# Attention scores on TensorE: each score product streams 100 key columns instead of 38

## The chip, the cores and the metric

The kernel runs on 1 core of one Trainium2 chip. The metric is the device time of one execution in microseconds (us), lower is better; several executions are timed and the median is told. One more execution is run under the hardware profiler, and the profile's rows are of that one.

## The reference

The model takes 16 images of 38 tokens (T = 38, width D = 256, 16 heads of 16) through a patch embedding, a recurrent mixing layer, a feed-forward layer, an attention layer and a layer of experts. The change lies in the attention layer, for which the reference computes, for each image and head:

```
scores = q @ k.T / sqrt(16)                       # 38 x 38
kth    = the 19th largest of each row of scores
keep   = (scores >= kth) & (scores >= thr)
out    = softmax(where(keep, scores, -inf)) @ v
```

## The kernel before

Five compute engines run their own instruction streams and wait for each other by semaphores; the order on each is that of the code.
The attention handles the 16 images one after another as a software pipeline. TensorE's turn k does the scores of image k, the transposes of the probabilities of image k - 2, the products with V of image k - 3 and the transposes of the output of image k - 4:

```
for k in range(B + 4):
    for fn, lag in ((scores, 0), (turn_probs, 2), (values, 3), (turn_out, 4)):
        if 0 <= k - lag < B:
            fn(k - lag, (k - lag) % 2)
    if k == 1:
        project_v()
```

- `scores` (L764) takes the 38 queries of 16 heads of an image, 608 rows, in five tiles of 128 result rows. POOL has written the queries into `qm` with every head's other channels zeroed (`mask_q`, L1635), so that one product of 128 (or 64) contraction rows gives the scores of several heads. There are six products, since the third tile needs both halves of the channels: two of them have 64 contraction rows, four have 128. The weights that TensorE loads are the 128 query rows, what streams past them are the image's 38 key columns of `kT`. The five tiles lie side by side in one PSUM bank (bank 0 or 1 by turns), 38 columns each.
- `copy_scores` (L1057) on ACT copies the 128 x 190 scores to `scS` in SBUF. DVE finds the threshold of every row in `topk` (eight largest, replace, twice, and eight largest again) and makes the mask `keep` of the image before at the head of the next one's turn (`keep_mask`, L1403; the last step of a turn is L1449). ACT takes the exponential, POOL multiplies by the mask (L1643), then prepares the queries of the image after next (L1635), then multiplies by the inverse sums (L1647).
- `turn_probs` (L774) transposes the probabilities, five products with a 128-column identity; `values` (L783) is 16 products of 38 rows and 16 columns, `turn_out` (L790) two small transposes.
- `project_v`, the product for V, is ten products of 256 columns (a helper, L499) after the scores of the first two images. ACT copies its five pieces out (L1070) behind the exponentials of the first image and ahead of the copy of the second image's scores.
- Before the loop, DVE zeroes `qm` (L1393) and ACT writes the queries and keys to `qT` and `kT` (L1048). `qT`, `kT`, `qm` and the other attention buffers are pieces of one SBUF region, `r2`.

Of the kernel before, what the change touches and what calls it, by code (L numbers as in the profile page):

```python
# [11 lines left out]
P = 128  # L12
B = 16
T = 38
# [7 lines left out]
KD = D // P  # L22
# [13 lines left out]
NEG = -3.0e38  # L36
PA, PW, PB, PK, PV, PR = range(6)
NV = 6
HG = 8
CW = D // HG  # L40
ST = 2 * HD * HD
ROW = HG * NV * CW

# [3 lines left out]
ACT = mybir.ActivationFunctionType  # L47
# [21 lines left out]
def past(n, k):  # L69

    return not isinstance(n, int) or n >= k
# [45 lines left out]
def build(nc, a, out):  # L117
    with ExitStack() as ctx:
        def sb(name, shape, dt=F32):
            return ctx.enter_context(nc.sbuf_tensor(name, shape, dt))  # L120

        def sem(name):
            return ctx.enter_context(nc.semaphore(name))
# [6 lines left out]
        def ps(bank, lo, hi, rows=P):  # L130
            return psum[0:rows, bank * 512 + lo:bank * 512 + hi]
# [38 lines left out]
        r2 = sb("r2", [P, 10240])  # L170

        def carve(region, at, *shape):
            n = 1
            for s in shape:
                n *= s
            v = region[:, at:at + n]
            if len(shape) == 1:
                return v
            names = ["x", "y", "z", "w"][:len(shape)]
            return v.rearrange(f"p ({' '.join(names)}) -> p {' '.join(names)}",  # L180
                               **dict(zip(names, shape)))

        pack = carve(r1, 0, NT, HG, NV, CW)
        scan_in = carve(r1, NT * ROW, T * NV * CW)
        EARLY, GU, DN = 4, KD * 2 * F, KF * D
# [21 lines left out]

        hgT, sqT = carve(r2, 0, KH, NP), carve(r2, KH * NP, KH, NP)

        qT, kT = carve(r2, 0, KD, B * T), carve(r2, 1216, KD * B * T)
        qm = carve(r2, 2432, 2, 864)
        without8, without16 = carve(r2, 4160, 5, T), carve(r2, 4350, 5, T)
        ex, keep, pm = carve(r2, 4540, 2, 5, T), carve(r2, 4920, 2, 5, T), carve(r2, 5300, 2, 5, T)
# [3 lines left out]
        scS = carve(r2, 8224, 2, 5, T)  # L218
# [61 lines left out]
        qm_zero, qm_ready, sc_mm, sc_ready, nb_ready, keep_ready, exp_ready, pm_ready, rinv_ready, pn_ready = [  # L280
            sem(n) for n in ("qm_zero", "qm_ready", "sc_mm", "sc_ready", "nb_ready", "keep_ready", "exp_ready",
                             "pm_ready", "rinv_ready", "pn_ready")]
# [51 lines left out]
        def tcol(t, v):  # L334

            return scan_in[:, bass.ds(t * (NV * CW) + v * CW, CW)].rearrange("p (h j) -> p h j", h=2)

# [18 lines left out]
        def _(sp):  # L356
# [36 lines left out]
            def repack(j):  # L393
# [4 lines left out]
                if j == 0:  # L398
                    for t in range(steps):
                        dst = scan_in[:, t * NV * CW:(t + 1) * NV * CW]  # L400
                        src = pack[t * B:(t + 1) * B, j].rearrange("p h v c -> p h (v c)")
# [4 lines left out]
                sp.wait_ge(packed_out, 16 * j)  # L406
                dst = scan_in[:, j * TPT * NV * CW:(j * TPT + steps) * NV * CW]
                sp.dma_start(dst.rearrange("p (t x) -> p t x", t=steps),
                             packed_dram[j * P:j * P + steps * B].rearrange("(t b) (h x) -> (b h) t x", b=B, h=HG))\
                  .then_inc(scan_loaded, 16)  # L410

            def fetch_o(j):
                steps = STEPS[j]
                sp.wait_ge(o_copied, -(-(j * TPT + steps) // GT))
                src = o_scan[:, j * TPT * CW:(j * TPT + steps) * CW].rearrange("p (t c) -> p t c", t=steps)
                sp.dma_start(o_dram[j * P:j * P + steps * B].rearrange("(t b) (h c) -> (b h) t c", b=B, h=HG), src)\
                  .then_inc(o_out, 16)
# [75 lines left out]
        def _(pe):  # L493
            mm = nc.tensor.matmul

            def layer(dst, lhs, rhs, chunks, inc=None):

                for k in range(chunks):
                    ins = mm(dst, lhs(k), rhs(k), start=(k == 0), stop=(k == chunks - 1))  # L499
                return ins  # L500
# [29 lines left out]
            for j in range(NT):  # L530
# [3 lines left out]
                dst = ps(j % 2, 0, D)  # L534
# [145 lines left out]
            for j in range(NT):  # L680
# [3 lines left out]
                for k in range(KD):  # L684
                    ins = nc.tensor.transpose(ps(1 + j % 2, 256 + k * P, 256 + (k + 1) * P),
                                              xn_tok[:, j, k * P:(k + 1) * P], ident[:])
# [13 lines left out]
            for m in range(KH):  # L700
# [5 lines left out]
                if m == 5:  # L706
                    pe.wait_ge(tern_ready, 2)
                    for c, col in ((0, LN2G), (1, LN2B)):
                        ins = layer(ps(6 + c, 0, D, 1), lambda k: pvec[:, col + k:col + k + 1],
                                    lambda k: w2t[:, k], KH)  # L710
# [4 lines left out]
                for lo, hi in ((0, 512), (512, NP)):  # L715
                    ins = layer(psum[:, base + lo:base + hi], lambda k: w1t[:, k, m * P:(m + 1) * P],
                                lambda k: xnT[:, k, B + lo:B + hi], KD)
# [3 lines left out]
            for c in range(2):  # L721
                ins = mm(ps(4, c * D, (c + 1) * D), ones[0:1, :], row2[0:1, c], start=True, stop=True)
# [15 lines left out]
            for w in range(2):  # L738
                for m in range(KD):
# [3 lines left out]
                    for lo, hi in ((0, 512), (512, NP)):  # L743
                        ins = layer(psum[:, base + lo:base + hi], lambda k: wat[:, w, k, m * P:(m + 1) * P],
                                    lambda k: xnT[:, k, B + lo:B + hi], KD)
# [10 lines left out]
            def scores(n, s):  # L756
                pe.wait_ge(qm_ready, n + 1)
                if past(n, 2):
                    pe.wait_ge(sc_ready, n - 1)

                for tile, parts in enumerate((
                        ((0, 0, 64),), ((128, 0, P),), ((256, 0, P), (384, 1, 64)), ((512, 1, P),), ((640, 1, P),))):
                    for i, (at, half, hi) in enumerate(parts):
                        ins = mm(ps(s, tile * T, (tile + 1) * T), qm[0:hi, s, at:at + P],  # L764
                                 kT[0:hi, half * B * T + n * T:half * B * T + (n + 1) * T],
                                 start=(i == 0), stop=(i == len(parts) - 1))
                ins.then_inc(sc_mm, 1)

# [27 lines left out]
# [7 lines that stand above are left out]
            pe.wait_ge(ot_ready, B)  # L803
            for j in range(NT):
                if j >= 2:
                    pe.wait_ge(h_ready, 3 * NT + j - 1)
                dst = ps(2 + j % 2, 0, D)
# [12 lines left out]
            for f in range(KF):  # L820
                if f == 1:

                    pe.wait_ge(oh_ready, 1)
                    for j in range(NT):
                        dst = ps(3, j * NE, (j + 1) * NE)
# [4 lines left out]
                for u in range(2):  # L830
                    n = 2 * f + u
# [5 lines left out]
                    for lo, hi in ((0, 512), (512, NP)):  # L837
                        ins = layer(psum[:, bnk * 512 + lo:bnk * 512 + hi],
                                    lambda k: wsh[:, k, u * F + f * P:u * F + (f + 1) * P],
                                    lambda k: xnT[:, k, B + lo:B + hi], KD)  # L840
# [50 lines left out]
        def _(act):  # L891
            fn = nc.scalar.activation
# [28 lines left out]
            def lora(j):  # L921
# [8 lines left out]
                fn(g_tok[:, j], ps(2 + b, 0, D), ACT.Copy)  # L930
                fn(pack[:, j, :, PR], ps(2 + b, 0, D).rearrange("p (h c) -> p h c", h=HG), ACT.Copy)
                fn(pack[:, j, :, PV], ps(4 + b, 0, D).rearrange("p (h c) -> p h c", h=HG), ACT.Copy)\
# [110 lines left out]
            for w in range(2):  # L1043
                for m in range(KD):
                    base = 2 * (1 + w * KD + m if w * KD + m < 3 else 1) * 512
                    dst = qT[:, m] if w == 0 else kT[:, m * B * T:(m + 1) * B * T]
                    act.wait_ge(q_mm, w * KD + m + 1)
                    fn(dst.rearrange("p (b t) -> p b t", b=B),  # L1048
                       psum[:, base:base + NTOK].rearrange("p (t b) -> p b t", b=B), ACT.Copy).then_inc(q_ready, 1)
            load_table(ACT.Exp)  # L1050

            def copy_scores(n, s):
                act.wait_ge(sc_mm, n + 1)
                if past(n, 2):
                    act.wait_ge(keep_ready, n - 1)
                    act.wait_ge(exp_ready, n - 1)
                fn(scS[:, s].rearrange("p i k -> p (i k)"), ps(s, 0, 5 * T), ACT.Copy).then_inc(sc_ready, 1)  # L1057

            def exps(n, s):
                act.wait_ge(nb_ready, n + 1)  # L1060
# [24 lines left out]
            def copy_oT(n, s):  # L1085
# [6 lines left out]
                ins.then_inc(ot_ready, 1)  # L1092

            pipeline(act, [(copy_scores, 0), (exps, 0), (copy_probs, 2), (copy_o, 3), (copy_oT, 4)], B, 2, 4)

# [9 lines left out]
            for j in range(NT):  # L1106
                ins = fn(xs_tok[:, j], xn_tok[:, j], ACT.Copy, scale=rt5[:, 1, j:j + 1])
# [33 lines left out]
        def _(dve):  # L1141
            v = nc.vector
# [206 lines left out]
            for k in range(KH):  # L1349
                ins = v.tensor_scalar(w2g[:, k, 0:D], w2t[:, k], pvec[:, LN2G + k:LN2G + k + 1], None, ALU.mult)  # L1350
            ins.then_inc(tern_ready, 1)

            for m in range(1, KH):
# [6 lines left out]
                ins = v.tensor_tensor(sqT[:, 0], sqT[:, 0], sqT[:, m], ALU.add)  # L1360
# [29 lines left out]

            dve.wait_ge(l_late, 16 * 5)
            dve.wait_ge(f2_mm, NT)
            v.memset(qm, 0.0).then_inc(qm_zero, 1)  # L1393
            step(v.tensor_scalar(thr[:], thr[:], 0.0, 1.0, ALU.max, ALU.min))
            step(v.tensor_scalar(thr[:], thr[:], 4.0, None, ALU.mult))
# [361 lines left out]
```

## Time and profile before

| | us |
|---|---|
| median of 3 runs | 623.88 (619.01 to 624.91) |
| the profiled execution | 623.58 |
| its span, first to last instruction | 621.7 |
| TensorE (PE) busy in it | 535.9 |
| DVE, POOL, ACT busy | 334.1, 186.9, 132.9 |

The mean granted clock of TensorE over the span is 0.817 of full speed; at any moment it is 1.00 (2.4 GHz) or 0.50 (1.2 GHz). PE is TensorE's matrix products, PEld its weight loads, which run beside them. In rows of a timeline the first number is the start, the second the length of a run of like instructions; a bracket tells how long the engine sat idle before it and what ended that.

### The profile page before, as it was taken

The page shows a single profiled execution, that of the slowest core. Times are in us where ns is not written, and L with a number is a line of the kernel's source. Part 1 is how long each engine was busy: PE and PEld are TensorE (multiplying, and loading weights), DVE is VectorE, ACT ScalarE, POOL GpSimd, SP SyncE. Part 2 cuts the span into 40 slices and gives each one's busy share as a digit, 9 for nine tenths or more (in the row PEclk, how much of TensorE's full clock was granted, in tenths as well). Part 3 has the DMA queues.
Part 4 walks back from the last instruction along what each step waited for, and adds up shares of the span by engine and source line. Part 5 has one row for each costly group of instructions (what it writes and reads, how often), then busy time and mean ns, then how long its engine had stood idle before and what let it go on. Part 6 is the DMA issues. An engine that isn't in the chain of part 4 may idle for free. (4 is left out here: it accounts for less than half of the span.)

```text
span 621.7 us, 8401 instructions
## 1 busy us (share of the span) xinstructions
PE 535.9 (86%) x2718; PEld 395.5 (64%) x2718; DVE 334.1 (54%) x1224; ACT 132.9 (21%) x379; POOL 186.9 (30%) x199
## 2 busy tenths in 40 slices
PE   4973977959959999289997969999999899999996
PEld 3651445736727667155485658888875567998885
DVE  0388987886778775664456267677633241000002
ACT  1122020200201000234311334344340311111210
POOL 0214664564555655620011133233211020000003
PEclk9975997988979999558997865555555589999999
DMA  8905602002012000290006510000000001149853
GB/s 267 367 2 136 202 1 101 2 39 81 0 67 48 9 0 18 81 337 1 0 1 228 186 41 7 7 6 6 8 6 0 0 24 41 33 142 314 297 167 94
DMA packets 36888, 52.34 MB, mean 84 GB/s; under 512 B 9441, under 2 KB 30379, under 8 KB 35860
## 3 DMA queue, kind: packets, MB, share of 16 engines
q1 hardware_dynamic: 36372, 50.55, 24.8%
q0 software_dynamic: 480, 1.31, 0.7%
q8 instruction: 22, 0.36, 0.3%
q14 instruction: 14, 0.11, 0.1%
HBM read 44.05 MB, written 9.90 MB: 87 GB/s over the span
## 5 line engine op out<-in xcount | busy, mean ns | idle before, releaser
L633 PE MATMUL psum<-sr,ident 128*128 128x128 f32 (+1 forms) x320 | 72.7, 385 | 0.5 <-ACT r L966 0.5
L1580 POOL TENSOR_TENSOR sr<-r 128x512 f32<-128x512 f32 x38 | 48.5, 1276 | 80.9 <-DVE r L1271 80.9
L499 PE MATMUL psum<-r 128*128 128x80 f32 (+2 forms) x432 | 69.9, 319 | 0.7 <-ACT r L1036 0.7
L633 PEld LDWEIGHTS psum<-sr,ident 128*128 128x128 f32 x320 | 61.2, 203 | 11.5 <-issue 8.6
L621 PE MATMUL psum<-r,ident 128*128 128x512 f32 x76 | 43.8, 660 | 23.8 <-DVE r L1259 23.7
L499 PEld LDWEIGHTS psum<-r 128*128 128x128 f32 (+1 forms) x432 | 57.0, 182 | 8.0 <-ACT r L1036 1.1
L764 PE MATMUL psum<-r 128*128 128x38 f32 (+1 forms) x192 | 48.0, 397 | 5.5 <-POOL r L1635 4.7
L617 PE MATMUL psum<-r,ident 128*128 128x512 f32 x76 | 43.4, 656 | 9.7 <-POOL r L1569 9.7
L1522 DVE TENSOR_TENSOR r<-r,psum 128x320 f32<-128x320 f32 x16 | 7.8, 488 | 78.7 <-ACT r L1128 78.7
L764 PEld LDWEIGHTS psum<-r 128*128 128x128 f32 (+1 forms) x192 | 43.6, 303 | 10.0 <-POOL r L1635 5.6
L1271 DVE TENSOR_TENSOR r<-r,psum 128x512 f32<-128x512 f32 x38 | 26.1, 687 | 33.0 <-PE psum L621 32.1
L1569 POOL TENSOR_TENSOR r<-r 128x512 f32<-128x512 f32 x38 | 40.8, 1075 | 2.9 <-DMA r<-r 2.9
L783 PEld LDWEIGHTS psum<-r 38*38 38x38 f32 x512 | 35.2, 178 | 6.7 <-issue 6.7
L783 PE MATMUL psum<-r 38*38 38x16 f32 x512 | 36.9, 224 | 0.5 <-ACT xnT L1091 0.5
L1545 POOL TENSOR_TENSOR rstd<-ve,neghalf 128x1 f32<-128x1 f32 x20 | 12.6, 631 | 76.2 <-DVE ve L1185 61.4
L617 PEld LDWEIGHTS psum<-r,ident 128*128 128x128 f32 x76 | 14.8, 207 | 31.6 <-issue 22.3
L621 PEld LDWEIGHTS psum<-r,ident 128*128 128x128 f32 x76 | 15.8, 216 | 28.1 <-DVE r L1259 26.9
L1678 POOL TENSOR_TENSOR cell<-neghalf 128x1 f32<-128x1 f32 x1 | 0.2, 193 | 95.4 <-DMA ys_dram<-r 95.4
L1643 POOL TENSOR_TENSOR r<-r 128x190 f32<-128x190 f32 x16 | 9.4, 585 | 61.6 <-issue 22.8
L1256 DVE TENSOR_TENSOR r<-r,psum 128x512 f32<-128x512 f32 x38 | 26.1, 686 | 1.7
L1265 DVE TENSOR_TENSOR r<-sa,psum 128x512 f32<-128x512 f32 x38 | 26.1, 687 | 1.3
L1259 DVE TENSOR_TENSOR r<-r,psum 128x512 f32<-128x512 f32 x38 | 25.8, 680 | 0.0
(238 smaller groups left out, 912.4 us busy)
## 6 DMA issues: line engine op xcount, KB each, us to landing
r<-in_gate_up SPq DMA_DIRECT2D x8, 1024.0 KB, 6.2
r<-in_down SPq DMA_DIRECT2D x12, 512.0 KB, 7.8
packed_dram<-r SPq DMA_DIRECT2D x4, 768.0 KB, 3.2
r<-packed_dram SPq DMA_DIRECT2D x3, 768.0 KB, 4.9
xs_dram<-in_zero SPq DMA_DIRECT2D x16, 128.0 KB, 2.6
w1t<-in_gate_up SPq DMA_DIRECT2D x2, 1024.0 KB, 5.6
sr<-in_down SPq DMA_DIRECT2D x4, 512.0 KB, 7.5
w2t<-in_gate_up SPq DMA_DIRECT2D x2, 1024.0 KB, 6.8
```

Source lines behind the costliest of these rows:

```text
L499: ins = mm(dst, lhs(k), rhs(k), start=(k == 0), stop=(k == chunks - 1))
L617: mm(ps(x_bank(t), 0, ST), ident[:], kv[t % 2], start=True, stop=False)
L621: mm(ps(x_bank(t), 0, ST), ident[:], decayed[t % 2], start=False, stop=True).then_inc(x_mm, 1)
L633: ins = mm(ps(0, 0, steps * CW), ident[:], src[:, jj], start=(jj == 0), stop=(jj == HD - 1))
L764: ins = mm(ps(s, tile * T, (tile + 1) * T), qm[0:hi, s, at:at + P], kT[0:hi, half * B * T + n * T:half * B * T + (n + 1) * T], start=(i == ...
L783: ins = mm(ps(6 + s, hh * HD, (hh + 1) * HD, T), ptS[0:T, s, hh * T:(hh + 1) * T], vS[0:T, s, hh * HD:(hh + 1) * HD], start=True, stop=True)
L1256: v.tensor_tensor(s4(prod), s4(before), along_i(awb(t, PA)), ALU.mult).then_inc(scan_step, 1)
L1259: v.tensor_tensor(s4(decayed[t % 2]), s4(before), along_i(awb(t, PW)), ALU.mult)\
L1265: v.tensor_tensor(s4(outer), along_j(sa[:].rearrange("p (h i) -> p h i", h=2)), along_i(awb(t, PB)), ALU.mult).then_inc(scan_step, 1)
L1271: v.tensor_tensor(after, outer, ps(x_bank(t), 0, ST), ALU.add).then_inc(s_ready, 1)
L1569: g.tensor_tensor(s4(kv[t % 2]), along_j(tcol(t, PV)), along_i(tcol(t, PK)), ALU.mult)\
L1580: g.tensor_tensor(s4(dst), s4(state[t % 2]), along_i(tcol(t, PR)), ALU.mult).then_inc(sr_ready, 1)
```

## The change

The score products stream 100 columns of the keys, the image's own 38 and the 62 that follow them, so that every tile of scores is 100 columns wide in its PSUM bank (500 of 512 columns) and the last 62 of each are never read. ACT's copy picks the 38 wanted of each tile. `kT` moves to another place in `r2` and gets 62 more columns behind the last image, which DVE zeroes with one more memset. The contraction rows of the six products stay as they were, 64 or 128; each gives 128 result rows.

```diff
--- before.py
+++ after.py
@@ -36,6 +36,7 @@
 NEG = -3.0e38
 PA, PW, PB, PK, PV, PR = range(6)
 NV = 6
+KW = 100
 HG = 8
 CW = D // HG
 ST = 2 * HD * HD
@@ -208,7 +209,7 @@
 
         hgT, sqT = carve(r2, 0, KH, NP), carve(r2, KH * NP, KH, NP)
 
-        qT, kT = carve(r2, 0, KD, B * T), carve(r2, 1216, KD * B * T)
+        qT, kT = carve(r2, 0, KD, B * T), carve(r2, 8608, KD, B * T + KW - T)
         qm = carve(r2, 2432, 2, 864)
         without8, without16 = carve(r2, 4160, 5, T), carve(r2, 4350, 5, T)
         ex, keep, pm = carve(r2, 4540, 2, 5, T), carve(r2, 4920, 2, 5, T), carve(r2, 5300, 2, 5, T)
@@ -761,8 +762,8 @@
                 for tile, parts in enumerate((
                         ((0, 0, 64),), ((128, 0, P),), ((256, 0, P), (384, 1, 64)), ((512, 1, P),), ((640, 1, P),))):
                     for i, (at, half, hi) in enumerate(parts):
-                        ins = mm(ps(s, tile * T, (tile + 1) * T), qm[0:hi, s, at:at + P],
-                                 kT[0:hi, half * B * T + n * T:half * B * T + (n + 1) * T],
+                        ins = mm(ps(s, tile * KW, (tile + 1) * KW), qm[0:hi, s, at:at + P],
+                                 kT[0:hi, half, n * T:n * T + KW],
                                  start=(i == 0), stop=(i == len(parts) - 1))
                 ins.then_inc(sc_mm, 1)
 
@@ -1043,7 +1044,7 @@
             for w in range(2):
                 for m in range(KD):
                     base = 2 * (1 + w * KD + m if w * KD + m < 3 else 1) * 512
-                    dst = qT[:, m] if w == 0 else kT[:, m * B * T:(m + 1) * B * T]
+                    dst = qT[:, m] if w == 0 else kT[:, m, 0:B * T]
                     act.wait_ge(q_mm, w * KD + m + 1)
                     fn(dst.rearrange("p (b t) -> p b t", b=B),
                        psum[:, base:base + NTOK].rearrange("p (t b) -> p b t", b=B), ACT.Copy).then_inc(q_ready, 1)
@@ -1054,7 +1055,8 @@
                 if past(n, 2):
                     act.wait_ge(keep_ready, n - 1)
                     act.wait_ge(exp_ready, n - 1)
-                fn(scS[:, s].rearrange("p i k -> p (i k)"), ps(s, 0, 5 * T), ACT.Copy).then_inc(sc_ready, 1)
+                fn(scS[:, s], ps(s, 0, 5 * KW).rearrange("p (i k) -> p i k", k=KW)[:, :, 0:T], ACT.Copy)\
+                    .then_inc(sc_ready, 1)
 
             def exps(n, s):
                 act.wait_ge(nb_ready, n + 1)
@@ -1390,6 +1392,7 @@
 
             dve.wait_ge(l_late, 16 * 5)
             dve.wait_ge(f2_mm, NT)
+            v.memset(kT[:, :, B * T:B * T + KW - T], 0.0)
             v.memset(qm, 0.0).then_inc(qm_zero, 1)
             step(v.tensor_scalar(thr[:], thr[:], 0.0, 1.0, ALU.max, ALU.min))
             step(v.tensor_scalar(thr[:], thr[:], 4.0, None, ALU.mult))
```

No instruction changes its place. On TensorE, where the attention begins (the names are the tile written and the tiles read, `r` for any piece of `r1` or `r2`; the size is rows by columns of the result), before:

```order
L499 MATMUL psum<-xnT,wat 128x128 x2
L764 MATMUL psum<-r 128x38 x12
L499 MATMUL psum<-wat,xnT 128x256 x10
L764 MATMUL psum<-r 128x38 x6
L774 MATMUL psum<-ident,r 38x128 x5
```

And with the change, where only the width of the score products differs:

```order
L500 MATMUL psum<-xnT,wat 128x128 x2
L765 MATMUL psum<-r 128x100 x12
L500 MATMUL psum<-wat,xnT 128x256 x10
L765 MATMUL psum<-r 128x100 x6
L775 MATMUL psum<-ident,r 38x128 x5
```

On DVE, between the last layer norm ahead of the attention and the preparation of the threshold, before:

```order
L1185 TENSOR_SCALAR ve<-mv 128x1
L1189 TENSOR_SCALAR xn_tok<-h_tok,mv,rstd 128x256 x2
L1393 MEMSET r 128x1728
L1394 TENSOR_SCALAR thr<-thr 128x1
L1395 TENSOR_SCALAR thr<-thr 128x1
```

And with the change, where the memset of 2 x 62 columns comes ahead of the one of `qm`:

```order
L1187 TENSOR_SCALAR ve<-mv 128x1
L1191 TENSOR_SCALAR xn_tok<-h_tok,mv,rstd 128x256 x2
L1395 MEMSET r 128x2x62
L1396 MEMSET r 128x1728
L1397 TENSOR_SCALAR thr<-thr 128x1
```

## Rows read from the trace of the kernel before

**Rows 1.** The page's granted clock in 40 slices, in tenths.

```profile
PEclk9975997988979999558997865555555589999999
```

**Rows 2.** Eight stretches: busy time of each engine, granted clock, DMA.

```profile
core 0: us, PE busy (x) PEld busy (x) DVE busy (x) ACT busy (x) POOL busy (x), PEclk, DMA share, GB/s
260.00:281.00 21.00, 16.14 (x41) 10.27 (x42) 15.03 (x40) 7.22 (x17) 3.15 (x5) 0.50 0.83 300
349.00:353.00 4.00, 3.63 (x24) 3.31 (x25) 1.15 (x13) 2.48 (x6) 0.00 (x0) 0.97 0.04 14
353.00:356.00 3.00, 3.00 (x9) 2.46 (x9) 2.72 (x29) 1.23 (x5) 0.00 (x0) 0.50 0.01 3
356.00:359.00 3.00, 3.00 (x14) 2.37 (x13) 0.00 (x0) 1.15 (x3) 0.00 (x0) 0.97 0.35 120
380.64:387.30 6.66, 6.66 (x53) 5.83 (x53) 4.62 (x42) 2.76 (x12) 2.26 (x3) 0.50 0.03 8
387.30:450.00 62.70, 62.70 (x472) 54.98 (x471) 42.59 (x387) 24.89 (x94) 20.85 (x28) 0.50 0.02 7
465.00:482.00 17.00, 16.48 (x36) 8.93 (x34) 5.70 (x19) 2.50 (x7) 2.50 (x4) 0.50 0.00 0
525.00:550.00 25.00, 25.00 (x193) 22.33 (x192) 2.43 (x5) 4.58 (x14) 0.00 (x0) 1.00 0.10 27
```

**Rows 3.** Timeline of one image in the attention loop.

```profile
380.64 3.20 PE L764 MATMUL psum<-r 64*128 64x38 f32 x12
...
383.64 1.27 PE L774 MATMUL psum<-ident,r 128*38 128x128 f32 x5
...
383.87 0.33 ACT L1057 ACTIVATE r<-psum 128x190 f32<-128x190 f32 x1 [2.55 <-PE psum L764]
...
384.33 0.36 DVE L1403 TENSOR_TENSOR r<-r,cthr 128x190 f32<-128x190 f32 x1 [1.83 <-ACT r L1057]
...
384.83 2.31 PE L783 MATMUL psum<-r 38*38 38x16 f32 x32
...
387.30 3.20 PE L764 MATMUL psum<-r 64*128 64x38 f32 x12
...
388.93 0.17 DVE L1449 TENSOR_TENSOR cthr<-r,thr 128x5 f32<-128x5 f32 x1
```

**Rows 4.** Timeline: products of 128, 256, 512 and 16 columns at clock 0.50.

```profile
260.65 0.69 PE L685 MATMUL psum<-ident,xn_tok 128*128 128x128 f32 x2 [11.99 <-DVE xn_tok L1334]
...
261.81 2.07 PE L499 MATMUL psum<-w,xnT 128*128 128x256 f32 x4 [0.47 <-ACT xnT L1027]
...
336.96 3.78 PE L499 MATMUL psum<-xnT,wat 128*128 128x512 f32 x4 [0.47 <-ACT xnT L916]
...
483.40 1.03 PE L499 MATMUL psum<-wrt,xnT 128*128 128x16 f32 x4 [0.53 <-ACT xnT L916]
```

**Rows 5.** Timeline: DVE's memset and POOL's first masks before the attention.

```profile
336.05 1.50 DVE L1393 MEMSET r<- 128x1728 f32 x1 [0.30 <-issue]
...
345.12 2.38 POOL L1635 TENSOR_TENSOR r<-r,cst 128x608 f32<-128x608 f32 x2 [9.82 <-issue]
```

**Rows 6.** Timeline: the attention's start, scores, V and the third image.

```profile
349.37 3.87 PE L764 MATMUL psum<-r 64*128 64x38 f32 x24 [0.77 <-ACT r L1048]
...
353.04 6.10 PE L499 MATMUL psum<-wat,xnT 128*128 128x256 f32 x20
...
359.18 0.38 ACT L1070 ACTIVATE g_tok<-psum 128x256 f32<-128x256 f32 x1 [0.48 <-PE psum L499]
...
359.81 0.36 DVE L1403 TENSOR_TENSOR r<-r,cthr 128x190 f32<-128x190 f32 x1 [3.93 <-ACT r L1057]
...
362.12 2.55 PE L764 MATMUL psum<-r 64*128 64x38 f32 x12 [2.98 <-POOL r L1635]
```

**Rows 7.** Groups by form of the whole run: count | busy us, mean ns | idle us.

```profile
L499 PE MATMUL psum<-r 128*128 128x80 f32 x256 | 30.0, 276 | 0.0
...
L810 PE MATMUL psum<-brow,ones 1*128 1x256 f32 x10 | 6.1, 710 | 0.0
```

## The prediction

> **What bounds the kernel now.** I read the page's clock line first, then the stretches, then one image of the attention, then the waits ahead of its loop. The clock line [rows 1] holds a long run of 5s in the right half. The table of stretches [rows 2] shows what that is: from 380.64 to 450 us TensorE is busy without a gap (6.66 of 6.66 us, 62.70 of 62.70) at a granted clock of 0.50, which is 1.2 GHz, while DVE is busy 4.62 us of 6.66, ACT 2.76 and POOL 2.26. So in this loop TensorE alone sets the pace, and the others wait for it: ACT's copy of the scores waits 2.55 us for the last score product, and DVE then 1.83 us for that copy [rows 3].
>
> One image takes 6.66 us (380.64 to 387.30), and the starts in [rows 3] cut it up: scores until 383.64 (3.00 us), five transposes until 384.83 (1.19), 32 value records and two small transposes until 387.30 (2.47). Each f32 product of the program is two records here, so the six score products are 12.
>
> **What the extra columns cost.** They add no instruction: 12 records an image, 192 in all, stream 100 columns instead of 38. Whether that costs time is read from three groups at the same 1.2 GHz with the same 128x128 weights [rows 4]. Four records of 512 columns take 3.78 us, four of 256 take 2.07: (3.78 - 2.07) / (4 x 256) = 1.67 ns a column where columns count. Four of 16 columns take 1.03 us. At 1.67 ns the 1.04 us between 16 and 256 would be 156 columns a record, so the other 84 cost nothing: up to about 256 - 156 = 100 columns lie under something else, which is the load of the next 128 columns of weights (the loads in the loop are busy 5.83 us of 6.66 [rows 2]). 38 and 100 are both under that edge, and five transposes of 128 columns in a row take 1.27 us [rows 3], no more a record than the scores' 12 in 3.20. So I take 0 for the steady records.
>
> Four of the 12 records stand next to a change from 64 to 128 contraction rows (the change leaves the row counts alone). No row shows 100 columns at such a place, so I bound them: 0 from below, since more columns cannot make a record shorter at the same clock, and from above 62 x 1.67 = 0.104 us each, 4 x 16 x 0.104 = 6.6 us. I take 0.3 us, near the low end, because the edge in [rows 4] was read from groups that each begin after a wait, the nearest thing to such a place.
>
> **What the other edits cost.** ACT's copy reads the same 190 scores in five pieces; it ends 0.3 us after it starts and is behind 2.55 us of waiting [rows 3], so 0. The added memset of 124 columns stands ahead of one of 1728 columns that takes 1.50 us [rows 5], so at that rate 0.11 us; who waits for the pair is POOL's first mask, which starts only at 345.12, 7.6 us after 337.55, so 0. If that cover were gone it would cost its 0.11 us once. The keys' new place moves no instruction.
>
> **What the columns may bring.** The change can only gain through the clock. There are two places, and I judge them apart.
>
> The first is the start. Two images' scores (24 records of 38 columns) run from 349.37 [rows 6] at 0.97; then the clock falls, with nothing else done in those 3.6 us, and the product of V begins at 0.50: 9 records in 353 to 356, and after the clock rose again 14 records in 356 to 359 [rows 2]. Unbroken records of 80 columns in the experts' stage keep 1.00 for 25 us and more ([rows 7], 525 to 550 in [rows 2]), so I expect that 24 records of 100 do too. Then the 20 records of V take 20 x 3.00 / 14 = 4.3 us instead of 6.10 [rows 6]: 1.8 us less. All of it is on the path: ACT copies the last piece of V at 359.18 when TensorE has made it, only then copies the second image's scores, DVE waits 3.93 us for that, then POOL masks, and TensorE waits 2.98 us for POOL at 362.12 [rows 6]. So the whole loop begins 1.8 us sooner.
>
> The second is the loop. Here I compare the loop to be with stretches that are denser and stayed at 0.50. 260 to 281 us alternates transposes of 128 columns with four records of 256 [rows 4], busy 16.14 of 21 us; 465 to 482 us is busy 16.48 of 17, but 10 of its 36 records have one contraction row [rows 7]; both at 0.50 throughout. What came before the rise at 356 us was an unbroken run of 256 columns on 128 rows [rows 2, 6]. The loop with 100 columns has 3.00 us of dense records in 6.66, a third of them on 64 rows, then transposes, then 2.47 us mostly of 16-column records on 38 rows. It looks like the stretches that stayed down, so I forecast 0.50 there and an image of 6.66 us as before.
>
> The Trainium skill, "TensorE: Matmul & The Clock Gate", section "Part 4: PE-mode transpose", says that transposes do not count as busy for the clock the way products do. This trace agrees as far as it goes (260 to 281 us stays at 0.50 with transposes between the products), and by that rule the loop's 1.19 us of transposes would not help it up either.
>
> **The sum.** The profiled execution took 623.58 us, 1.88 us around its span of 621.7; the median of the three runs is 623.88, 0.3 us above it. 623.58 - 1.8 + 0.3 = 622.1 us. The bounds of this case: if the third and fourth images' scores are also caught at full clock, about 1.5 us more each at most (12 records take 3.00 us here and half of that at 2.4 GHz), 623.6 - 1.8 - 3.0 = 618.8; without the gain at the start and with all 6.6 us of cost, 630.2.
>
> **The rivals.**
>
> The clock rises in the loop. Then the four parts of an image, 6.66 us of TensorE at 1.2 GHz, halve to 3.3, and the next bound is DVE: from its mask at 384.33 to its last threshold at 388.93 + 0.17 is 4.77 us of steps that follow each other [rows 3]. So an image would save 6.66 - 4.77 = 1.89 us, and the gapless stretch 380.64 to 450 holds 69.4 / 6.66 = 10.4 of them: 19.7 us, 602.4 us. Were it high for half of the images, 612. For it: 45% of the loop's time would now hold 100-column records back to back. Against it: the two stretches above, and that TensorE, once bound by DVE, would be idle 1.4 us of every 4.8 and the clock would have reason to fall. The Trainium skill, "TensorE: Matmul & The Clock Gate", section "HAM oscillation — how this bites in real kernels", advises padding thin products so that TensorE's clock stays up; by that rule this rival is what comes, 602 us, and no stretch of this trace, which has no 100-column scores, decides on it.
>
> The columns are not hidden at all. Each of the 192 records pays 0.104 us: 20 us, 642 to 644 us; this would need the weight load not to run beside the stream in this pattern (64 and 128 rows in turn). Against it stand the 12 records in 3.20 us against 5 transposes in 1.27, and [rows 4]. It decides for slower from a third of that on, 6.2 us.
>
> The change does nothing to the clock anywhere: the fall at 353 us comes all the same, or in the other runs was never there. Then 623.6 + 0.3 = 623.9 us.
>
> **How the numbers follow.** The forecast, a start at full clock and a loop at half, 0.62; nothing anywhere 0.12; the loop's clock up in most or half of the images 0.19; the columns paid in full or by a third and more 0.07. The likeliest gives 622.1. The range must leave out no more than 2 in 10: the first two cases, 618.8 to 630.2, hold 0.74, and I go down to 611, half of the loop at full clock, for the rest. About 1% is what a measurement of this kernel can tell from no change: 6.2 us, that is below 617.6 or above 630.1. Faster 0.19, within it 0.74, slower 0.07.
>
> **What would show it.** Right: the scores' 12 records still about 3.2 us in the loop, images 6.6 to 6.7 us apart at 0.50, the stretch of V at 1.00 and 4.3 us long, the third image's scores some 2 us sooner. Wrong: 1.00 anywhere in the middle of the loop, DVE without its wait for the scores' copy; or score groups well over 3.3 us at the same clock.

## The result, and the profile after

The change made the kernel slower by a little: 625.69 us (median of 20 runs, 621.77 to 631.92) against 622.95 us before (20 runs, 616.94 to 628.3). The ratio is 1.0067, interval 1.0042 to 1.0092, so 4.2 us more (2.6 to 5.7). The ratios in this document compare only runs in the kernel's fast state, so they differ a little from the quotients of the medians, which here are 2.7 us apart. The profiled execution took 625.77 us with a span of 623.9, against 623.58 and 621.7 before. The forecast was 1.8 us less; the time went the other way, inside the range.

The page's granted clock, in 40 slices, answers to [rows 1]:

```profile
PEclk9975998978979999559997965555555589999999
```

The 5s of the loop are all still there. Ahead of them the slice from some 342 to 357 us, in which V begins, is a 9 where it was an 8. Three stretches of after show it, as [rows 2] did for before: the product of V, one image of the loop, and the rest of the loop.

```profile
core 0: us, PE busy (x) PEld busy (x) DVE busy (x) ACT busy (x) POOL busy (x), PEclk, DMA share, GB/s
352.40:356.80 4.40, 4.40 (x22) 3.65 (x21) 2.62 (x29) 2.28 (x8) 0.00 (x0) 1.00 0.25 86
371.69:378.80 7.11, 7.11 (x53) 5.95 (x52) 4.67 (x43) 2.54 (x10) 2.26 (x3) 0.50 0.02 5
378.80:450.00 71.20, 71.20 (x514) 59.62 (x513) 45.85 (x415) 27.42 (x103) 22.78 (x31) 0.50 0.02 6
```

V now runs at 1.00, where 9 of its records were at 0.50 before [rows 2]. The loop runs at 0.50 as before, and TensorE is still busy without a gap.

The timeline of after holds both halves of the answer. Its first three rows here answer to [rows 6], the rest, one image of the loop, to [rows 3]:

```profile
348.46 4.11 PE L765 MATMUL psum<-r 64*128 64x100 f32 x24 [0.77 <-ACT r L1049]
...
352.41 4.50 PE L500 MATMUL psum<-wat,xnT 128*128 128x256 f32 x20
...
359.90 2.09 PE L765 MATMUL psum<-r 64*128 64x100 f32 x12 [2.99 <-POOL r L1638]
...
385.87 3.61 PE L765 MATMUL psum<-r 64*128 64x100 f32 x12
...
389.27 1.27 PE L775 MATMUL psum<-ident,r 128*38 128x128 f32 x5
...
389.64 0.33 ACT L1058 ACTIVATE r<-psum 128x190 f32<-128x190 f32 x1 [3.11 <-PE psum L765]
...
390.10 0.36 DVE L1406 TENSOR_TENSOR r<-r,cthr 128x190 f32<-128x190 f32 x1 [2.44 <-ACT r L1058]
...
390.47 2.31 PE L784 MATMUL psum<-r 38*38 38x16 f32 x32
...
392.95 3.61 PE L765 MATMUL psum<-r 64*128 64x100 f32 x12
```

**The start gained.** V takes 4.50 us instead of 6.10. The 24 score records ahead of it last 352.41 - 348.46 = 3.95 us instead of 3.67. From the first scores to the third image's it is 359.90 - 348.46 = 11.44 us instead of 12.75 [rows 6]: 1.31 us less.

**The loop lost.** An image takes 392.95 - 385.87 = 7.08 us instead of 6.66 [rows 3], 0.42 us more. Of this 0.40 us lies in the scores, 389.27 - 385.87 = 3.40 us until the transposes start, where it was 3.00; transposes, values and the copy are as long as before. ACT and DVE wait 0.56 and 0.61 us longer for the scores than in [rows 3]: they follow TensorE, and nothing hides its loss. From the third image's scores to the last four small transposes behind the loop (465.02 us before, 467.73 after) it is 107.83 us instead of 102.90: 4.93 us more. With the start that makes 3.6 us for the attention, close to the 4.2 us of the timed runs. The spans of the two profiled executions differ by only 2.2 us, because the rest of that pair went the other way: the first scores begin 0.91 us sooner in the profile of after (348.46 against 349.37), and what follows the attention is 0.5 us shorter.

Which records pay is seen in the row of the weight loads, TensorE's other half. The same image of after, loads alone; a bracket is idle time of the loader:

```profile
385.76 0.58 PEld L765 LDWEIGHTS psum<-r 64*128 64x128 f32 x2
386.52 0.93 PEld L765 LDWEIGHTS psum<-r 128*128 128x128 f32 x4 [0.18 <-issue]
387.62 0.50 PEld L765 LDWEIGHTS psum<-r 64*128 64x128 f32 x2 [0.18 <-issue]
388.30 0.93 PEld L765 LDWEIGHTS psum<-r 128*128 128x128 f32 x4 [0.18 <-issue]
```

The 12 loads fall into 2, 4, 2 and 4, with a pause of the loader each time the row count changes between 64 and 128. In the kernel before the same 12 loads stand as one piece in this view:

```profile
380.53 3.16 PEld L764 LDWEIGHTS psum<-r 64*128 64x128 f32 x12
```

That piece hides three shorter pauses. Between the end of one load and the start of the next, the trace of before has 0.075 us at each of the three row changes, too little to break the row; in after it is 0.178 us. The difference is 0.103 us a change, the price of 62 columns.

### The profile page after: what moved, and what is told of

Same layout as the page of the kernel before. It is cut to its first block and busy times, and to the rows that moved or that the text cites. A ratio compares the mean times of both kernels' runs of the same rounds, so it can differ in the third digit from the quotient of the medians.

```text
span 623.9 us, 8402 instructions
## 1 busy us (share of the span) xinstructions
PE 538.4 (86%) x2718; PEld 393.9 (63%) x2718; DVE 334.2 (54%) x1225; ACT 132.9 (21%) x379; POOL 187.2 (30%) x199
## 3 DMA queue, kind: packets, MB, share of 16 engines
q0 software_dynamic: 480, 1.31, 0.7%
## 5 line engine op out<-in xcount | busy, mean ns | idle before, releaser
L765 PE MATMUL psum<-r 128*128 128x100 f32 (+1 forms) x192 | 53.1, 427 | 5.7 <-POOL r L1638 4.9
```

The source lines that it names most:

```text
L765: ins = mm(ps(s, tile * KW, (tile + 1) * KW), qm[0:hi, s, at:at + P], kT[0:hi, half, n * T:n * T + KW], start=(i == 0), stop=(i == len(par ...
```

## The experiments

The theory at this point: 62 more columns at 1.67 ns are 0.104 us of a record, and 4 x 0.104 = 0.42 us. So four of the 12 records pay in full and eight pay nothing. The candidates for the four were the three row changes inside an image's six products (64, 128, 128, 64, 128, 128 rows) and the edge to the transposes. The rivals: the other edits cost it; or every record pays a smaller part. Periods of an image, scores to scores, carry most verdicts, since one trace gives them to 0.01 us and they repeat from image to image.

### Without row changes, and the edits alone

The first kernel (e1), on top of the change, gives all six products 128 rows (the extra query rows hold zeros):

```diff
-    ((0, 0, 64),), ((128, 0, P),), ((256, 0, P), (384, 1, 64)), ((512, 1, P),), ((640, 1, P),))):
+    ((0, 0, P),), ((128, 0, P),), ((256, 0, P), (384, 1, P)), ((512, 1, P),), ((640, 1, P),))):
```

> Edit on the changed kernel: the two products with 64 contraction rows take all 128 (the extra query rows hold zeros), 100 columns kept. Theory 'row change': in the trace of the changed kernel a score record that follows a change between 64 and 128 rows is followed only 0.33 us later at 1.2 GHz (0.23 with 38 columns), and the others 0.21 as before; with one row count inside the group three such changes and their waits go, the twelve records shrink from 3.61 us to about 2.9, an image from 7.08 to about 6.3 us, and with 100 columns the start's clock stays up: ratio to the kernel before 0.988 to 0.993 if the clock stays at 1.2 GHz in the loop. If these denser groups let the clock rise in the loop, an image comes down to DVE's 4.8 us: ratio about 0.95 to 0.97. Rival 'the columns cost wherever they stand': 12 x 0.035 us more an image stay, images of 7.0 us, ratio 1.004 to 1.007.

The second (e2) makes the same edit on the kernel before, so it streams 38 columns.

> Edit on the kernel before: the two products with 64 contraction rows take all 128, 38 columns kept. Theory 'row change': three changes of row count an image go, twelve records 2.8 us in place of 3.20, an image 6.25 us in place of 6.66, clock 1.2 GHz in the loop as before: ratio 0.989 to 0.993, and the same images as with 100 columns on 128 rows to 0.1 us, unless the clock rises there. Rival 'the columns cost wherever they stand': images 0.4 us shorter than those of 100 columns on 128 rows, or no change against the kernel before if the row counts do not matter, ratio 0.998 to 1.002.

The third (e3) keeps every edit of the change (buffer, memset, copy in pieces, places in PSUM) and streams 38 columns:

```diff
-    ps(s, tile * KW, (tile + 1) * KW), ... kT[0:hi, half, n * T:n * T + KW],
+    ps(s, tile * KW, tile * KW + T), ... kT[0:hi, half, n * T:n * T + T],
```

> Edit on the changed kernel: the products stream 38 columns again, into tiles that still lie 100 apart; the keys' new place, ACT's copy in five pieces and the memset stay. Theory 'row change': records 3.20 us, images 6.66 us, ratio to the kernel before 0.998 to 1.002. Rival 'the other edits cost it' (a slower copy out of PSUM, the keys' new place): images stay at 7.0 us or more, ratio 1.004 to 1.008.

The fourth (e4) streams 100 columns and puts the two products of 64 rows first, so one row change inside the image is left of three:

```diff
-    for tile, parts in enumerate((((0, 0, 64),), ((128, 0, P),), ((256, 0, P), (384, 1, 64)), ...)):
+    for tile, at, half, hi, first, last in (
+            (0, 0, 0, 64, True, True), (2, 384, 1, 64, True, False), (2, 256, 0, P, False, True),
+            (1, 128, 0, P, True, True), (3, 512, 1, P, True, True), (4, 640, 1, P, True, True)):
```

> Edit on the changed kernel: the two products with 64 rows come first, one behind the other, then the four with 128; 100 columns, same products. Theory 'row change': one change inside the group instead of three, twelve records about 3.1 us in place of 3.61, images about 6.55 us in place of 7.08, ratio 0.992 to 0.998 with the start's gain. Rival 'the columns cost wherever they stand' or 'the other edits': images 7.0 us, ratio 1.004 to 1.008.

The medians, against 621.24 us of the kernel before: e1 614.12 us, ratio 0.9873 (0.9821 to 0.9924); e2 616.53, 0.9903 (0.9865 to 0.994); e3 623.78, 1.0009 (0.9971 to 1.0047); e4 620.39, 0.9955 (0.9916 to 0.9995). The timelines, two score groups of each in a row; first e1, with its transposes between:

```profile
387.47 2.88 PE L765 MATMUL psum<-r 128*128 128x100 f32 x12
390.15 1.27 PE L775 MATMUL psum<-ident,r 128*38 128x128 f32 x5
...
393.95 2.88 PE L765 MATMUL psum<-r 128*128 128x100 f32 x12
```

Then e2:

```profile
385.15 2.78 PE L764 MATMUL psum<-r 128*128 128x38 f32 x12
...
391.53 2.78 PE L764 MATMUL psum<-r 128*128 128x38 f32 x12
```

e3:

```profile
388.06 3.20 PE L765 MATMUL psum<-r 64*128 64x38 f32 x12
...
394.73 3.20 PE L765 MATMUL psum<-r 64*128 64x38 f32 x12
```

And e4, with its loads in a fence of their own:

```profile
385.06 3.11 PE L765 MATMUL psum<-r 64*128 64x100 f32 x12
...
391.64 3.11 PE L765 MATMUL psum<-r 64*128 64x100 f32 x12
```

```profile
384.96 1.01 PEld L765 LDWEIGHTS psum<-r 64*128 64x128 f32 x4
386.14 1.78 PEld L765 LDWEIGHTS psum<-r 128*128 128x128 f32 x8 [0.18 <-issue]
```

- e3's image of 6.67 us and its ratio say that the other edits cost nothing. That rival is out.
- e1 against e2, both without row changes: 6.48 and 6.38 us. 62 columns more on all 12 records cost 0.10 us an image, one record's price. So columns do not cost everywhere, and the one that pays here is put down to the edge to the transposes (s1, below, bears this out). The image of e1 was expected at 6.3 us and is 0.2 us longer.
- e4 has two such places, one row change and that edge, and its loads show one pause. An image takes 6.58 us, 0.50 less than in after.
- e2 against before: without row changes the image is 0.28 us shorter at 38 columns too (6.38 against 6.66). So row changes have a price of their own. The starts of single records in the traces give it. In the kernel before, the two steps from record to record around a row change take 0.34 and 0.23 us, where two steps elsewhere take 0.21 each: 0.145 us a change, 0.43 us for three. In e2 0.15 us of this is lost again at the head of the group, where a first product of 128 rows starts later behind the small transposes. By these prices e4, with one change and a head of 64 rows, should take 6.66 - 2 x 0.145 + 2 x 0.104 = 6.58 us, and it does.

### How the price grows with the columns

Half of the 62 extra columns (d1, one execution):

```diff
-KW = 100
+KW = 69
```

> Edit on the changed kernel: 69 columns, halfway between 38 and 100; rows 64 and 128 as before. Theory 'row change, column by column': next to a change of row count no column is hidden, so the wait there goes in a line with the columns: 0.28 us between the records there (0.233 with 38, 0.326 with 100), twelve records 3.41 us, images 6.87 us. Rival 'row change, from an edge on': columns there are free up to some edge, so 69 gives either the images of 38 (6.66) or, past the edge, clearly less than halfway (under 6.8).

```profile
389.95 3.39 PE L765 MATMUL psum<-r 64*128 64x69 f32 x12
...
396.81 3.40 PE L765 MATMUL psum<-r 64*128 64x69 f32 x12
```

The image takes 6.86 us, 0.20 more than before; half of 0.42 is 0.21. So the price at these four places goes with the columns, and no part of them is free that the two sizes could show. The pauses of the loader say the same: 0.075 us at 38 columns, 0.125 at 69 and 0.178 at 100, at each of the three row changes. The time of that one execution was 622.61 us.

### Which four records: before a change or behind it

Three kernels (s1, s2, s3; one execution each) stream 100 columns in some of the six products and 38 in the rest. The first one's line, on top of the change, is this, and both slices end at `wide`; the second has `(0, 128, 512)` in it, the third `(128, 512)`:

```diff
+    wide = KW if at in (256, 640) else T
```

When the first two were written I held that the product behind a change pays. The wide ones of s1 are the third product (before a change) and the sixth (before the transposes); those of s2 the first (before a change) and the second and fifth (behind a change, before an equal count).

> Edit on the changed kernel: 100 columns only in the two of six score products that follow one of the same row count (the third and the sixth), 38 in the four others. Theory 'row change': these two are hidden by the weight loads, twelve records 3.20 us, images 6.66 us as in the kernel before. Rival 'the columns cost wherever they stand': a third of the 0.42 us stays, images 6.80 us.

> Edit on the changed kernel: 100 columns only in three of the four score products that follow a change of row count (the first, the second and the fifth), 38 in the others. Theory 'row change': three fourths of the 0.42 us, images 6.97 us, and twelve records about 3.5 us. Rival 'the columns cost wherever they stand': half of it, images 6.87 us.

Score groups of s1:

```profile
388.25 3.41 PE L766 MATMUL psum<-r 64*128 64x38 f32 x12
...
395.13 3.41 PE L766 MATMUL psum<-r 64*128 64x38 f32 x12
```

Its loads in the same image:

```profile
388.14 1.58 PEld L766 LDWEIGHTS psum<-r 64*128 64x128 f32 x6
389.90 1.50 PEld L766 LDWEIGHTS psum<-r 64*128 64x128 f32 x6 [0.18 <-issue]
```

And s2, score groups and then loads:

```profile
389.58 3.31 PE L766 MATMUL psum<-r 64*128 64x100 f32 x12
...
396.35 3.30 PE L766 MATMUL psum<-r 64*128 64x100 f32 x12
```

```profile
389.48 0.58 PEld L766 LDWEIGHTS psum<-r 64*128 64x128 f32 x2
390.23 2.51 PEld L766 LDWEIGHTS psum<-r 128*128 128x128 f32 x10 [0.18 <-issue]
```

s1's image takes 6.88 us, two records' price; s2's 6.77, one. My placing was the wrong way round: the product *before* a change pays. The loader's longer pause stands behind just that wide product, behind six records in s1 and behind two in s2; at the other row changes of s1 and s2 it pauses 0.075 us as in the kernel before. The amended theory was then put to a kernel whose wide products, the second and fifth, each stand before one of equal row count:

> Edit on the changed kernel: 100 columns only in the second and the fifth of the six score products, which follow a change of row count but come before a product of the same row count. The two kernels before this one read as 6.88 and 6.77 us an image, which the theory 'after a change' gave as 6.66 and 6.97. Amended theory 'before a change': a product's columns are exposed, 0.104 us, where the next one's weights cannot be loaded beside it, that is before a change of row count, and before the transposes, whose own loads are too short to cover it: here neither product stands so, images 6.66 us, twelve records 3.20. The theory as it was, 'after a change': 2 x 0.104 more, images 6.87 us. Rival 'the columns cost wherever they stand': 6.80 us.

```profile
381.94 3.20 PE L766 MATMUL psum<-r 64*128 64x38 f32 x12
...
388.60 3.20 PE L766 MATMUL psum<-r 64*128 64x38 f32 x12
```

6.66 us, as with no wide product at all. The starts of single records in these traces also say why the placing was easy to get wrong. The step behind the first wide record is 0.09 us longer wherever it stands, behind a change too (0.33 us in s3 instead of 0.23). Where a 38-column product of the same row count follows, the delay is given back (in s2 and s3 one step takes 0.12 us instead of 0.21). It stays only where the wide product is the last one ahead of a row change or of the transposes. (The three executions took 626.8, 621.5 and 618.59 us; no verdict rests on single times.)

### What would bring the clock up

e1's clock was at 1.00 for half an image or so twice in the loop (the other time at 435 us); it has 100 columns on 128 rows throughout:

```profile
core 0: us, PE busy (x) PEld busy (x) DVE busy (x) ACT busy (x) POOL busy (x), PEclk, DMA share, GB/s
368.00:404.00 36.00, 36.00 (x274) 32.20 (x272) 24.83 (x227) 14.38 (x53) 11.81 (x16) 0.50 0.02 7
404.00:407.00 3.00, 2.57 (x43) 2.26 (x42) 2.90 (x27) 1.97 (x8) 1.76 (x2) 1.00 0.02 6
```

So four kernels test the rival of the risen clock by adding work: one or two products of 384 columns and 128 rows an image, ahead of the transposes, whose result nothing reads. j1 (one) and j2 (two) add them to e1 (100 columns), j3 (one) and j4 (two) to e2 (38 columns). With two it reads:

```diff
+    for i in range(2):
+        mm(ps(3 + 2 * s, P, 512), ident[:], wat[:].rearrange("p w k n -> p (w k n)")[:, 0:512 - P],
+           start=True, stop=True)
```

> Edit on the kernel with 128 rows and 100 columns: ahead of the transposes of each image one more product, 384 columns of a weight matrix on 128 rows, whose result is never read (two records, 1.28 us at 1.2 GHz, 0.64 at 2.4). Theory 'the columns of the change sit where the loop cannot use them; unbroken ones raise the clock': the loop runs at 2.4 GHz, an image takes 4.8 to 5.1 us, bound by DVE, and the output products behind the loop start at 2.4 GHz too: ratio 0.94 to 0.965. Rival 'the clock stays down in this loop whatever is streamed': images of 7.7 us, ratio 1.015 to 1.025.

> As the one with one filling product, with two of them (four records, 2.56 us at 1.2 GHz, 1.28 at 2.4). Theory: 2.4 GHz throughout, TensorE busy 4.5 to 4.8 us an image and DVE 4.6, images of 4.8 to 5.3 us, no better than with one: ratio 0.945 to 0.975. Rival 'the clock stays down': images of 9.0 us, ratio 1.045 to 1.06.

> As the one with one filling product, but with 38 columns in the scores. If the 100 columns of the scores do part of the work for the clock, the clock is down for more of the loop here: images between 4.8 and 7.6 us, ratio 0.96 to 1.02. If the filling product alone is enough: images of 4.8 to 5.1 us, ratio 0.94 to 0.965, the same as with 100 columns.

> Two filling products ahead of the transposes, 128 rows, but 38 columns in the scores. If the filling products carry the clock by themselves: 2.4 GHz through the loop, images of 4.8 to 5.0 us, ratio 0.955 to 0.97, the same as with 100 columns. If the 100 columns are needed beside them: the clock is down for part of the loop, images between 5 and 9 us, ratio 0.975 to 1.04.

j1: 604.33 us, ratio 0.9727 (0.9656 to 0.9799). j2: 598.02, 0.9614 (0.9538 to 0.9689), the fastest kernel of the study. j4: 607.43, 0.9781 (0.9705 to 0.9858). j3's four runs lie between 618.31 and 639.6 us, too far apart to decide anything. j1 missed its expected ratio (0.94 to 0.965), as its clock did not stay up throughout. The stretch 368 to 428 us of j1, j2, j3 and j4 in turn (columns as above):

```profile
368.00:428.00 60.00, 55.89 (x625) 45.63 (x624) 52.31 (x470) 29.44 (x115) 26.64 (x35) 0.90 0.03 9
```

```profile
384.24:389.17 4.93, 4.93 (x56) 4.00 (x56) 4.71 (x44) 2.68 (x12) 2.26 (x3) 1.00 0.04 11
...
368.00:428.00 60.00, 59.94 (x680) 48.28 (x679) 55.09 (x502) 31.05 (x121) 27.11 (x36) 1.00 0.03 9
```

```profile
368.00:428.00 60.00, 60.00 (x437) 48.31 (x437) 36.85 (x332) 22.59 (x81) 18.09 (x24) 0.56 0.02 7
```

```profile
368.00:428.00 60.00, 60.00 (x562) 44.77 (x561) 48.28 (x436) 28.09 (x104) 24.36 (x32) 0.83 0.02 8
```

In j2 the loop stays at 1.00, and an image takes 4.93 us although TensorE does more in it. DVE is busy 4.71 of these 4.93 us, where it was 4.62 of 6.66 [rows 2]; TensorE shows no idle time in it either, so which of the two sets that pace stays open. One image of j2, TensorE alone:

```profile
384.24 1.58 PE L765 MATMUL psum<-r 128*128 128x100 f32 x12
385.66 1.52 PE L775 MATMUL psum<-wat,ident 128*128 128x384 f32 x4
387.02 0.71 PE L778 MATMUL psum<-ident,r 128*38 128x128 f32 x5
387.65 1.34 PE L787 MATMUL psum<-r 38*38 38x16 f32 x32
```

What follows: the columns that are never read do help the clock in company. With two products added, 100 columns (j2) beat 38 (j4), and the intervals of their ratios do not touch; with one, the stretch is at 0.90 (j1) against 0.56 (j3), in one profile each. By themselves, with the row counts of the kernel, they leave the loop at 0.50. An expected part failed too: the output products behind the loop, hoped to run at full clock in j1 and j2, take 2.08 us for four as in the kernel before, so the clock had fallen again by then.

## Why the prediction was wrong

The step that failed is the term for the records at the row changes: "Four of the 12 records stand next to a change from 64 to 128 contraction rows", of which it said "I take 0.3 us, near the low end, because the edge in [rows 4] was read from groups that each begin after a wait". It measured 0.42 us an image, the upper bound of 0.104 us for each of four records; over the loop 4.93 us (14 images at 0.42 would be 5.9; but the third image's scores, in after still at 1.00 throughout, took 2.09 us instead of 2.55). With 4.9 in place of 0.3, and the start's 1.3 as it came, the sum is 3.6 us above the time before. The sum also holds 0.3 us only once, where the text names two such terms, this one and the 0.3 us between the median and the profiled execution; with both it gives 622.4.

Why the choice was bad can be seen in the rows that it leaned on. Every group of [rows 4] has 128 rows throughout, so the hiding seen there is that of a load with the same row count as the running product; none of these rows holds a change, and a wait ahead of a group says nothing on one. The places were not quite right either. Three of the paying records stand before a row change (s1, s2 and s3 show before, not behind). The fourth stands before the transposes, as e1 against e2 and s1 show. So that it was four in all was partly luck. Transposes load only 38 columns, and that such a load is too short to cover 100 is argued, not shown.

Step by step, the rest:

- **TensorE alone sets the pace.** Right: 71.20 of 71.20 us busy, and ACT's and DVE's waits grew with the scores. The prediction's own sign of being wrong came: score groups of 3.61 us at the same clock.
- **Steady records cost 0.** Right: s3's 6.66 us.
- **The other edits cost 0.** Right: e3, 1.0009 (0.9971 to 1.0047) and 6.67 us an image.
- **The start at full clock.** Right in kind: V took 4.50 us where 4.3 was forecast, at 1.00. The net gain was 1.31 us, not 1.8, as V took 0.2 us longer than forecast and the 24 score records ahead of it themselves became 0.28 us longer, which the sum had not charged.
- **The loop stays at 0.50.** Right, for all of 371.69 to 450 us, but one of its two supports was weak. The stretch from 260 to 281 us was at 0.50 in the profiles of before and after; in those of e2, e3, d1 and s3, where its code is the same, 266 to 275 us ran at 1.00. So whether that stretch "stayed down" depends on the execution. 100-column scores alone did not bring the loop up (0.50), more 128-row work beside them did (j2, 1.00, 4.93 us an image). The Trainium skill, "TensorE: Matmul & The Clock Gate", section "HAM oscillation — how this bites in real kernels", advises padding thin products for a loop in which TensorE waits for DMA between its products; this loop has no such waits, and here the padding by itself did not raise the clock.
- **The rival "the columns are not hidden at all".** Its mechanism, a load that does not run beside the stream, was the true one at the row changes. It had a chance of 0.07, for a price in full or from a third on (6.2 us and more), while the case of only the row changes, 6.6 us, had been folded into the forecast's own range.
- **The rival of the risen clock** did not come with the change, but was priced about right: 19.7 us forecast for a loop bound by DVE at 4.77 us an image. j2, with equal row counts and two products added, has images of 4.93 us and a ratio worth 24.0 us of 622.36 (19.4 to 28.8). e1's ratio puts 7.9 us of this down to the change with equal row counts, which leaves some 16 us for the clock.

On overlap the Trainium skill ("TensorE: Matmul & The Clock Gate", section "Part 3: Packing small matmuls — row/col tiling") says in one place that a weight load runs beside products in flight only where their row groups differ; in another it also allows a load into the background weight buffer. By the first alone it would be the other way than measured: with the same rows the load hid all 62 columns (s3, 6.66 us), and with 64 and 128 rows in turn it hid none (s2, 6.77 us with one such wide product, the loader pausing 0.18 us behind it). The measurement decides; whether the background buffer is what made the difference, no run here shows.

## What to carry to other kernels

In this kernel, columns that hide under the next weight load were free only where the next product kept the same row count. So count the places where the row count changes, and the edges to other kinds of products, and price the product ahead of each at the columns' full rate. Do not wait for the loader's row to show a break: the kernel before paused 0.075 us at each change, and its row showed none. Where an edge is read from other groups, look first whether these groups hold the pattern in question at all, and if not, let the upper bound stand in the sum. When TensorE at half clock sets the pace and the next engine has room, even work that is thrown away can pay: two products more an image took 24 us off here, together with the 100 columns and equal row counts.

## What the runs showed of the hardware

- Row changes cost something even with 38 columns: 6.66 us an image with three of them, 6.38 with none, 0.9903 (0.9865 to 0.994) of the time. The loader's pause at a change grew in a line with the columns of the product ahead of it: 0.075, 0.125 and 0.178 us at 38, 69 and 100.
- Whether V started at full clock went with what the score records ahead of it were, in one profile of each kernel. V took 4.50 us (after), 4.51 (e4) and 4.59 (e1, j1, j2) behind 100 columns, 4.60 (e2, j3, j4) behind 38 columns on 128 rows throughout, but 6.10 (before), 6.09 (e3), 5.88 (d1, 69 columns), 5.86 (s1), 6.00 (s2) and 6.09 (s3) where 64 rows went with 38 columns in some or all products, or with 69. So the columns are one way to that gain, and equal row counts another, which shortens the loop as well (6.38 us an image in e2).
